# A two-layer transformer on one Trainium2 core: the written-out order of five engines and the map of PSUM banks, laid out anew

## The chip, the cores and the metric

The kernel runs on one core of one Trainium2 chip. The metric is the device time of one execution in microseconds, the median over several runs. The engines that matter are TensorE (PE in the rows), VectorE (DVE), ScalarE (ACT), GpSimd (POOL) and SyncE (SP), which issues all DMAs.

## What is computed

64 sequences of 128 tokens with 256 channels pass through four stages, each of the form x = x + f(layernorm(x)):

```
x = x + L0_xattn(norm(x), ctx)   # stage a: rotary retention over ctx, 16 heads of 16, decay instead of softmax, gated
x = x + L0_ffn(norm(x))          # stage b: token shift, sigmoid(xr @ W_r) * (relu(xk @ W_k)^2 @ W_v)
x = x + L1_xattn(norm(x), ctx)   # stage c: softmax attention over ctx with a key mask, 16 heads
x = x + L1_ffn(norm(x))          # stage d: silu(gate) * up, hidden width 768, then down
```

## The kernel before

The work is cut into 32 groups of two sequences. A group passes through a software pipeline over four passes of one loop body: pass k does the projections `q` and `k` of stage a for group n = k+1, the rest of a and the start of b for u = k, the end of b and stage c for j = k-1, and the end of c and stage d for i = k-2. The body is written out once for each engine as a fixed list of calls. Nothing is reordered at run time: each engine works its list from top to bottom, and each instruction waits on semaphores that count up. The passes for k from -1 to 1 and the last ones are unrolled, the others are a hardware loop.

Products are taken in three parts, high times high, high times low and low times high, so that every operand `x` exists as `x_hi` (written by ScalarE, mostly) and as `x_lo`, the remainder (written by VectorE or GpSimd). A call such as `a_q` issues the 8 matmuls with `x_hi`, the call `a_q_lo` the 4 with `x_lo`.

Calls that the change and the prediction speak of:

- On TensorE: `c_v_lo` (values of stage c, from `c_lo`), `a_q`, `a_k`, `b_key`, `d_down`, the transposes `c_y_T`, `a_q_T`, `a_k_T`, the attention products `a_attend` and `c_attend`.
- On VectorE: `a_rotate(n, 0)` and `a_rotate(n, 1)` (three instructions each, which read a bank and write `cd_p`), `c_y`, `c_values`, `b_k2`, `b_mixed`, `c_masks` (`mask_add` from `mask_row`), `a_decay` (eight in a pass), `b_shift`, and `b_xk_lo`, which GpSimd did before.
- On GpSimd: `ctx_lo` (writes `c_lo`; it waits until `c_v_lo` of the group before has read the old one), `a_rotated(n, 0)` and `(n, 1)` (write `ab_p`, for `a_q_T` and `a_k_T`), `b_xr_lo` (`cd_x_lo`), `c_xb`, `b_k2_lo`.

`a_attend(u, 1)` waits for the last of the `a_decay` calls. `BANK_ITEMS` gives for each of the eight PSUM banks the cyclic order of its users; a user waits until the one before it has been read.

Of the kernel before, what the change touches and what calls it, by code (L numbers as in the profile page):

```python
# [54 lines left out]
    "bank0": [["recept", 1], ["v", 0], ["gate", 0], ["rough3", 1], ["c_k", 0], ["c_score1", 1], ["a_out", 0],  # L55
        ["c_score7", 1]],
    "bank1": [["a_score1", 0], ["hidden0", 2], ["rough0", 1], ["rough6", 1], ["c_score3", 1], ["c_score6", 1]],
    "bank2": [["a_score2", 0], ["a_score5", 0], ["c_q", 1], ["rough5", 1], ["max_T", 1], ["hidden5", 2], ["q", -1],
        ["q_T", -1]],
    "bank3": [["c_out", 2], ["a_score7", 0], ["rough1", 1], ["hidden2", 2], ["c_score2", 1], ["a_y_T", 0], ["c_o_T0", 1],  # L60
        ["c_o1", 1], ["k", -1]],
    "bank4": [["mix", 1], ["a_score0", 0], ["a_score4", 0], ["hidden1", 2], ["hidden3", 2], ["c_score5", 1], ["x1_T", 0],
        ["key", 0]],
# [81 lines left out]
def build(nc, io):  # L145
    ctx = ExitStack()
    with ctx:
# [166 lines left out]
        def _(sp):  # L314
# [27 lines left out]
            def body(k):  # L342

                n = group(k + 1)
                i = group(k - 2)
                if n is not None:
                    load_x(n)
                    load_ctx(n)
                if i is not None:
                    store(i)  # L350
                if n is not None:
                    mask(n)
# [35 lines left out]
            mask(1)  # L388
# [10 lines left out]
        def _(pe):  # L399
# [464 lines left out]
            def body(k):  # L864
# [41 lines left out]
                if j is not None:  # L906
                    c_rough(j, 0)
                if i is not None:
                    d_hidden(i, 1)
                if u is not None:  # L910
                    a_o_T(u)
                if i is not None:
                    d_hidden_lo(i, 1)
                    d_hidden(i, 2)
                if j is not None:
                    c_rough(j, 1)
                if i is not None:
                    d_hidden_lo(i, 2)
                if u is not None:
                    c_k(u)  # L920
                if i is not None:
                    d_down(i, 0)
                if u is not None:
                    c_k_lo(u)
                if i is not None:
                    d_hidden(i, 3)
                    d_hidden_lo(i, 3)
                    d_down_lo(i, 0)
                    d_hidden(i, 4)
# [43 lines left out]
                if n is not None:
                    a_q(n)
                    a_q_lo(n)
                if i is not None:
                    d_down(i, 5)
                    d_down_lo(i, 5)
                if n is not None:
                    a_k(n)  # L980
# [29 lines left out]
        def _(act):  # L1010
# [170 lines left out]
            def body(k):  # L1181
# [4 lines left out]
                i = group(k - 2)  # L1186
                if beginning(k, 0):
# [60 lines left out]
                if j is not None:
                    qv_low(j)
                if i is not None:  # L1250
                    d_h_hi(i, 2)
# [4 lines left out]
                if j is not None:  # L1256
                    act.wait_ge(*S["c_kcols"].after(j))
# [691 lines left out]
```

## Time and profile before

| what | value |
|---|---|
| median of 3 runs | 1572.52 us (1570.97 to 1574.6) |
| the profiled execution's own time | 1574.02 us |
| its span | 1572.2 us |
| PE busy | 1504.4 us, 96% of the span |
| DVE busy | 1307.8 us, 83% |
| POOL busy | 1022.0 us, 65% |
| ACT busy | 944.4 us, 60% |

A busy share counts the time in which at least one instruction of the engine is in progress. Matmuls overlap one another, so what TensorE can do is read better from the spacing of their starts than from their durations. For the other engines the start-to-start distance of neighbours is also the better price of an instruction, since about 0.08 us of each instruction's record overlaps the next one.

### The profile page before, as it was taken

To read this page: it belongs to the slowest core of one execution; us is meant where nothing else is said; L and a number is where in the kernel's file an instruction comes from. 1 tells how busy PE (TensorE), PEld (TensorE's weight loads), DVE (VectorE), ACT (ScalarE), POOL (GpSimd) and SP (SyncE) were. 2 spreads that over 40 slices of the span, in tenths; PEclk is the share of its full clock that TensorE was granted. 3 is DMA by queue.
4 is the path that set the end of the run, shared out by engine and by line. 5 is a ranking of instruction groups with operands and counts; after the bars stand their busy time and mean duration, and the time that the engine had idled before them with its cause. 6 is when DMAs were issued, how large, how long until landed. Compare 5 with 4: busy or idle time off the path is not lost.

```text
span 1572.2 us, 51662 instructions
## 1 busy us (share of the span) xinstructions
PE 1504.4 (96%) x18050; PEld 1395.8 (89%) x18050; DVE 1307.8 (83%) x2713; ACT 944.4 (60%) x1811; POOL 1022.0 (65%) x1674
## 2 busy tenths in 40 slices
PE   5689999999999999999999999999999999999986
PEld 4669999999999999999999999999999999999976
DVE  5668898888898888889888889888888988888853
ACT  4356666566656566666656665656666665666552
POOL 4556676766676676667676667667666767666642
PEclk7789999999999999999999999999999999999998
DMA  6000000000000000000000000000000000000000
GB/s 218 1 15 16 20 20 20 19 8 20 13 20 20 20 7 20 13 20 20 20 19 8 20 13 20 20 20 7 20 13 20 20 20 20 7 20 13 8 8 15
DMA packets 29500, 33.19 MB, mean 21 GB/s; under 512 B 2272, under 2 KB 27168, under 8 KB 29344
## 3 DMA queue, kind: packets, MB, share of 16 engines
q1 hardware_dynamic: 29472, 32.81, 6.4%
q8 instruction: 18, 0.29, 0.1%
q14 instruction: 10, 0.08, 0.0%
HBM read 24.42 MB, written 8.39 MB: 21 GB/s over the span
## 4 chain that ended last, share of the span: by engine, by line
PE 74%; DVE 14%; issue 6%; ACT 3%; POOL 2%; DVEq 1%; DMA 1%; SPq 0%; POOLq 0%; ACTq 0%
PE bank L415 16%; PE bank L431 11%; PE bank L422 8%; PE bank L438 6%; PE bank L448 6%; PE bank L852 5%; PE bank L587 4%; PE bank L462 4%; DVE cd_p L1368 3%; PE bank L788 2%; DVE cd_p L1370 2%; PE bank L469 2%; PE bank L860 2%; PE bank L474 2%; DVE ab_t L1442 2%
## 5 line engine op out<-in xcount | busy, mean ns | idle before, releaser
L1775 POOL TENSOR_TENSOR h_lo<-cd_t,h_hi 128x256 fp32r<-128x256 f32 x192 | 172.7, 906 | 180.2 <-ACT h_hi L1159 180.2
L1475 DVE TENSOR_REDUCE mx<-bank 128x4 f32<-128x512 f32 x256 | 158.7, 682 | 41.7 <-PE bank L728 41.7
L1144 ACT ACTIVATE cd_p<-bank,kcols 128x512 f32<-128x512 f32 x256 | 185.3, 780 | 4.1 <-PE bank L770 2.0
L1404 DVE TENSOR_TENSOR ab_p<-bank,decay 128x512 f32<-128x512 f32 x256 | 161.5, 683 | 4.1 <-PE bank L587 2.0
L415 PE MATMUL bank<-cd_x_hi,d_gate_hi 128*128 128x256 f32 x384 | 106.6, 299 | 0.8 <-ACT cd_x_hi L1019 0.8
L852 PE MATMUL bank<-d_down_hi,h_hi 128*128 128x256 f32 x384 | 105.6, 297 | 0.0
L415 PE MATMUL bank<-cd_x_hi,d_up_hi 128*128 128x256 f32 x384 | 101.0, 283 | 0.0
L415 PE MATMUL bank<-cd_x_hi,d_up_lo 128*128 128x256 f32 x384 | 100.9, 284 | 0.0
L415 PE MATMUL bank<-cd_x_hi,d_gate_lo 128*128 128x256 f32 x384 | 100.7, 284 | 0.0
L852 PE MATMUL bank<-d_down_lo,h_hi 128*128 128x256 f32 x384 | 99.5, 281 | 0.0
L1507 DVE SCALAR_TENSOR_TENSOR cd_t<-cd_t,bank 128x256 f32<-128x256 f32 x192 | 79.8, 416 | 19.6 <-ACT cd_t L1152 15.5
L1159 ACT ACTIVATE h_hi<-cd_t 128x256 fp32r<-128x256 f32 x192 | 79.6, 414 | 24.1 <-DVE cd_t L1509 21.6
L1741 POOL TENSOR_TENSOR ab_p<-cd_p 128x512 f32<-128x512 f32 x64 | 83.2, 1299 | 12.8 <-DVE cd_p L1370 12.8
L1152 ACT ACTIVATE cd_t<-bank 128x256 f32<-128x256 f32 x192 | 73.3, 382 | 28.0 <-PE bank L422 18.4
L422 PE MATMUL bank<-cd_x_lo,d_gate_hi 128*128 128x256 f32 x384 | 88.3, 311 | 0.0
L1509 DVE TENSOR_TENSOR cd_t<-bank,cd_t 128x256 f32<-128x256 f32 x192 | 81.5, 425 | 6.6
L860 PE MATMUL bank<-d_down_hi,h_lo 128*128 128x256 f32 x384 | 79.7, 289 | 0.1
L852 PEld LDWEIGHTS bank<-d_down_hi,h_hi 128*128 128x128 f32 x384 | 72.4, 189 | 6.8 <-issue 6.7
L415 PEld LDWEIGHTS bank<-cd_x_hi,d_gate_hi 128*128 128x128 f32 x384 | 73.3, 191 | 5.4 <-issue 1.1
L422 PE MATMUL bank<-cd_x_lo,d_up_hi 128*128 128x256 f32 x384 | 77.8, 284 | 0.0
L587 PE MATMUL bank<-ab_p,ab_v 128*32 128x128 f32 x2048 | 70.0, 278 | 3.9 <-DVE ab_p L1404 3.3
L415 PEld LDWEIGHTS bank<-cd_x_hi,d_gate_lo 128*128 128x128 f32 x384 | 73.6, 192 | 0.0
(271 smaller groups left out, 5626.6 us busy)
## 6 DMA issues: line engine op xcount, KB each, us to landing
xin<-in_x SPq DMA_DIRECT2D x32, 256.0 KB, 2.7
cin<-in_ctx SPq DMA_DIRECT2D x32, 256.0 KB, 2.9
out_x<-cd_xb SPq DMA_DIRECT2D x32, 256.0 KB, 2.2
decay<-in_decay SPq DMA_DIRECT2D x1, 1024.0 KB, 7.1
d_gate_landed<-in_d_gate SPq DMA_DIRECT2D x1, 768.0 KB, 7.0
d_up_landed<-in_d_up SPq DMA_DIRECT2D x1, 768.0 KB, 8.6
d_down_landed<-in_d_down SPq DMA_DIRECT2D x1, 768.0 KB, 9.6
bias<-in_bias SPq DMA_DIRECT2D x1, 512.0 KB, 8.1
```

Source lines behind the costliest of these rows:

```text
L415: pe.matmul(bank[:, o * 256:(o + 1) * 256], w[:, c, col:col + P], x_hi[:, c, :], start=(o == 0 and c == 0 and w is W[n][0]), stop=False, s ...
L422: ins = pe.matmul(bank[:, o * 256:(o + 1) * 256], W[n][0][:, c, col:col + P], x_lo[:, c, :], start=False, stop=(c == NC - 1), skip_group_c ...
L431: pe.matmul(bank[:, s * D:(s + 1) * D], x_hi[:, c, s * P:(s + 1) * P], w[:, c, :], start=(s == 0 and c == 0 and w is W[n][0]), stop=False, ...
L438: ins = pe.matmul(bank[:, s * D:(s + 1) * D], x_lo[:, c, s * P:(s + 1) * P], W[n][0][:, c, :], start=False, stop=(c == NC - 1), skip_group ...
L448: ins = pe.transpose(bank[:, o:o + P], src[:, s * D + c * P:s * D + (c + 1) * P], ident[:])
L587: ins = pe.matmul(o[32 * g:32 * g + 32, (c * GS + s) * P:(c * GS + s + 1) * P], v, AB.p[:, g, c, par, :], start=(par == 0), stop=(par == 1 ...
L852: pe.matmul(acc[:, s * D:(s + 1) * D], h_hi[:, i % 2, s * P:(s + 1) * P], w, start=(i == 0 and s == 0 and w is w_hi), stop=False, skip_gro ...
L860: ins = pe.matmul(acc[:, s * D:(s + 1) * D], h_lo[:, i % 2, s * P:(s + 1) * P], w_hi, start=False, stop=(i == NHC - 1), skip_group_check=True)
L1144: act.activation(flat(CD.p[:, g]), bank[:], ACT.Exp, bias=kcols[:, s, 1:2], scale=kcols[:, s, 0:1]).then_inc(r.drained(f"c_score{4 * s + g ...
L1404: dve.tensor_tensor(AB.p[:, g].rearrange("k c a q -> k c (a q)"), bank[:].rearrange("k (c n) -> k c n", c=NC), decay[:].rearrange("k (c h) ...
L1475: dve.tensor_reduce(mx[:].rearrange("q (c g) s a -> q g s c a", g=4)[:, g, s], bank[:].rearrange("q (c a k) -> q c a k", c=NC, a=2), AX_X, ...
L1775: pool.tensor_tensor(h_lo[:, i % 2, :], CD.t1[:, half_], raw(h_hi[:, i % 2, :]), ALU.subtract).then_inc(S["d_h_lo"].sem, 1)
```

## The change

All operations are kept, and their number with them. What is new is the order of the calls on all engines, the bank of most items, and the engine of one call: `b_xk_lo` goes from GpSimd to VectorE. The diff cut to its core (the bank table shows two lines of each side, and most moves inside the lists are left out):

```diff
 BANK_ITEMS = {
-    "bank1": [["a_score1", 0], ["hidden0", 2], ["rough0", 1], ["rough6", 1], ["c_score3", 1], ["c_score6", 1]],
-    "bank5": [["k_T", 0], ["x3_T", 2], ["c_x_T", 1], ["rough2", 1], ["d_acc", 2]],
+    "bank1": [["a_score1", 0], ["a_score5", 0], ["c_k", 0], ["max_T", 1], ["hidden5", 2], ["c_v", 0]],
+    "bank5": [["q_T", 0], ["gate", 0], ["c_x_T", 1], ["rough3", 1], ["d_acc", 2]],
...
@@ vector
+            def b_xk_lo(u):
+                dve.wait_ge(*S["b_xk_hi"].after(u))
+                dve.tensor_tensor(flat(CD.k_lo), AB.qk[:, 0, :], raw(flat(CD.k_hi)), ALU.subtract).then_inc(S["b_xk_lo"].sem, 1)
...
+                if i is not None:
+                    low(i, "c_y_T", "c_y_hi", flat(CD.y[:, 1]), flat(CD.y[:, 0]))
+                if j is not None:
+                    b_k2(j)
...
-                    c_masks(u)
+                    b_xk_lo(u)
+                    c_values(u)
                 if n is not None:
                     a_rotate(n, 1)
-                if u is not None:
-                    c_values(u)
-                    b_k2(u)
-                if j is not None:
-                    low(j, "c_y_T", "c_y_hi", flat(CD.y[:, 1]), flat(CD.y[:, 0]))
@@ gpsimd
-            def b_xk_lo(u):
-                pool.wait_ge(*S["b_xk"].after(u))
-                pool.wait_ge(*S["b_xk_hi"].after(u))
-                pool.tensor_tensor(flat(CD.k_lo), AB.qk[:, 0, :], raw(flat(CD.k_hi)), ALU.subtract).then_inc(S["b_xk_lo"].sem, 1)
...
+                    b_xr_lo(j)
+                if i is not None:
+                    c_xb(i)
+                if u is not None:
+                    a_rotated(u, 1)
+                if j is not None:
                     b_k2_lo(j)
...
-                if u is not None:
-                    b_xk_lo(u)
-                if n is not None:
-                    a_rotated(n, 0)
-                if u is not None:
-                    b_xr_lo(u)
...
-                    a_rotated(n, 1)
-                if j is not None:
-                    c_xb(j)
+                    a_rotated(n, 0)
```

The first place is the turn of the loop on VectorE, from the second half of `c_y` (its last row writes `cd_qk`) to the head of the next pass. Before:

```order
L1498 TENSOR_TENSOR cd_qk<-bank,rz 128x256
L1470 TENSOR_SCALAR mask_add<-mask_row 128x256
L1368 TENSOR_TENSOR cd_p<-bank,rope 128x512
L1370 TENSOR_TENSOR cd_p<-bank,rope 128x256 x2
L1395 TENSOR_TENSOR cd_v<-bank,bias 128x32x16
L1451 TENSOR_TENSOR ab_t<-bank,ab_qk 128x512
L1337 TENSOR_TENSOR cd_y<-bank,cd_y 128x512
```

and now:

```order
L1496 TENSOR_TENSOR cd_qk<-bank,rz 128x256
L1442 TENSOR_TENSOR cd_k_lo<-ab_qk,cd_k_hi 128x512
L1389 TENSOR_TENSOR cd_v<-bank,bias 128x32x16
L1362 TENSOR_TENSOR cd_p<-bank,rope 128x512
L1364 TENSOR_TENSOR cd_p<-bank,rope 128x256 x2
L1331 TENSOR_TENSOR cd_y<-bank,cd_y 128x512
L1449 TENSOR_TENSOR ab_t<-bank,ab_qk 128x512
```

The subtraction that writes `cd_k_lo` has come in ahead of `c_values` (it writes `cd_v`) and of `a_rotate(n, 1)`; the mask row has gone to the middle of the pass, between the `a_decay` calls of the two sequences.

The second place is the turn of the loop on GpSimd, from `ctx_lo` to `b_k2_lo` (it writes `ab_y`). Before:

```order
L1722 TENSOR_TENSOR c_lo<-cin,c_hi 128x512
L1785 TENSOR_TENSOR cd_k_lo<-ab_qk,cd_k_hi 128x512
L1741 TENSOR_TENSOR ab_p<-cd_p 128x512
L1790 TENSOR_TENSOR cd_x_lo<-ab_t,cd_x_hi 128x512
L1741 TENSOR_TENSOR ab_p<-cd_p 128x512
L1734 TENSOR_TENSOR cd_xb<-x,bias 128x512
L1794 TENSOR_TENSOR ab_y<-ab_t,ab_y 128x512
```

and now (the loop's branch stands behind the second row):

```order
L1726 TENSOR_TENSOR c_lo<-cin,c_hi 128x512
L1745 TENSOR_TENSOR ab_p<-cd_p 128x512
L1789 TENSOR_TENSOR cd_x_lo<-ab_t,cd_x_hi 128x512
L1738 TENSOR_TENSOR cd_xb<-x,bias 128x512
L1745 TENSOR_TENSOR ab_p<-cd_p 128x512
L1793 TENSOR_TENSOR ab_y<-ab_t,ab_y 128x512
```

One row is gone, so that `a_rotated(n, 0)` follows `ctx_lo` directly, and `c_xb` now stands ahead of the second `a_rotated`.

The third place is TensorE around the second `c_attend` of a pass (`cd_p` against `cd_v`), in an unrolled pass. Before:

```order
L448 MATMUL bank<-ident,ab_t 128x128 x4
L860 MATMUL bank<-d_down_hi,h_lo 128x256 x2
L788 MATMUL bank<-cd_p,cd_v 32x128 x16
L438 MATMUL bank<-c_v_hi,c_lo 128x256 x4
L852 MATMUL bank<-d_down_hi,h_hi 128x256
```

and now:

```order
L852 MATMUL bank<-d_down_lo,h_hi 128x256
L788 MATMUL bank<-cd_p,cd_v 32x128 x16
L860 MATMUL bank<-d_down_hi,h_lo 128x256 x2
L438 MATMUL bank<-c_v_hi,c_lo 128x256 x4
L483 MATMUL bank<-ident,cd_t 128x128 x4
```

The last `d_down` and its low part now come ahead of `c_v_lo` (L438); in the looped passes `a_q` and `a_q_lo` do as well.

## Rows read from the trace of the kernel before

**Rows 1.** The page: busy us by engine, its share of the span, instructions.
```profile
PE 1504.4 (96%) x18050; PEld 1395.8 (89%) x18050; DVE 1307.8 (83%) x2713; ACT 944.4 (60%) x1811; POOL 1022.0 (65%) x1674
```

**Rows 2.** A window of one pass: busy us (count) of PE, PEld, DVE, ACT, POOL; granted clock.
```profile
780.00:826.40 46.40, 46.12 (x570) 43.03 (x564) 40.47 (x84) 29.06 (x56) 31.71 (x52) 1.00 0.05 17
```

**Rows 3.** Tile ab_k_lo: count, min/median/max ns, first and last start.
```profile
L1387 DVE TENSOR_TENSOR ab_k_lo<-bank,ab_k_hi x32: 657/692/694, 26.2 to 1465.5; 128x512 fp32r<-128x512 f32 x32
```

**Rows 4.** Timeline of PE in a steady pass: start us, us, operation.
```profile
811.98 0.28 PE L431 MATMUL bank<-c_out_lo,cd_y 128*128 128x256 f32 x1
812.44 0.74 PE L438 MATMUL bank<-c_out_hi,cd_y 128*128 128x256 f32 x4 [0.17 <-DVE cd_y L1337]
...
813.49 0.60 PE L448 MATMUL bank<-ident,ab_p 128*128 128x128 f32 x4
...
824.85 0.64 PE L422 MATMUL bank<-ab_y,c_q_hi 128*128 128x256 f32 x4
825.49 1.08 PE L587 MATMUL bank<-ab_p,ab_v 128*32 128x128 f32 x32
```

**Rows 5.** Timeline of DVE from the turn of the loop to the last a_decay.
```profile
807.73 0.68 DVE L1513 SCALAR_TENSOR_TENSOR cd_xb<-bank,cd_xb 128x512 f32<-128x512 f32 x1
808.33 0.24 DVE L1495 RECIPROCAL rz<-bank 128x16 f32<-128x16 f32 x1
...
808.95 0.38 DVE L1470 TENSOR_SCALAR mask_add<-mask_row 128x256 bf16<-128x256 int32 x1
809.25 0.68 DVE L1368 TENSOR_TENSOR cd_p<-bank,rope 128x512 f32<-128x512 f32 x1
...
810.51 0.67 DVE L1395 TENSOR_TENSOR cd_v<-bank,bias 128x512 f32<-128x512 f32 x1
811.11 0.67 DVE L1451 TENSOR_TENSOR ab_t<-bank,ab_qk 128x512 f32<-128x512 f32 x1
...
815.95 0.68 DVE L1458 SCALAR_TENSOR_TENSOR ab_p<-ab_t,bank 128x512 f32<-128x512 f32 x1
...
822.11 1.29 DVE L1404 TENSOR_TENSOR ab_p<-bank,decay 128x512 f32<-128x512 f32 x2
```

**Rows 6.** Timeline of POOL at the turn of the loop.
```profile
804.67 1.59 POOL L1722 TENSOR_TENSOR c_lo<-cin,c_hi 128x512 fp32r<-128x512 f32 x1 [0.63 <-ACT c_hi L1014]
...
807.89 1.29 POOL L1741 TENSOR_TENSOR ab_p<-cd_p 128x512 f32<-128x512 f32 x1 [0.18 <-DVE cd_p L1370]
809.13 1.35 POOL L1790 TENSOR_TENSOR cd_x_lo<-ab_t,cd_x_hi 128x512 fp32r<-128x512 f32 x1
```

**Rows 7.** Tiles ab_p and c_lo: min/median/max ns of one instruction.
```profile
L1418 DVE TENSOR_TENSOR ab_p<-ab_t,gn_rstd x32: 691/1222/1267, 49.3 to 1487.1; 128x512 f32<-128x512 f32 x32
...
L1722 POOL TENSOR_TENSOR c_lo<-cin,c_hi x32: 1274/1587/1595, 12.8 to 1454.9; 128x512 fp32r<-128x512 f32 x32
```

**Rows 8.** Timelines of DVE and POOL: the stretch of the normalisation of stage a.
```profile
790.24 1.22 DVE L1418 TENSOR_TENSOR ab_p<-ab_t,gn_rstd 128x512 f32<-128x512 f32 x1
...
789.73 2.33 POOL L1775 TENSOR_TENSOR h_lo<-cd_t,h_hi 128x256 fp32r<-128x256 f32 x2
```

**Rows 9.** Timelines of PE and DVE: spacing of matmul calls, and PE's end to DVE's start.
```profile
795.68 0.64 PE L438 MATMUL bank<-a_out_hi,ab_y 128*128 128x256 f32 x4
...
796.35 0.69 DVE L1431 TENSOR_TENSOR ab_xb<-bank,ab_xb 128x512 f32<-128x512 f32 x1 [1.24 <-PE bank L438]
...
803.27 0.74 PE L438 MATMUL bank<-c_v_hi,c_lo 128*128 128x256 f32 x4
803.85 0.28 PE L431 MATMUL bank<-a_q_hi,ab_x_hi 128*128 128x256 f32 x1
...
804.81 0.64 PE L438 MATMUL bank<-a_q_hi,ab_x_lo 128*128 128x256 f32 x4
805.29 0.28 PE L852 MATMUL bank<-d_down_hi,h_hi 128*128 128x256 f32 x1
805.77 0.40 PE L860 MATMUL bank<-d_down_hi,h_lo 128*128 128x256 f32 x2
```

More of the change, by code:

```diff
@@ L869, in body @@
                 i = group(k - 2)
+                if i is not None:
+                    c_y_T(i)
+                if j is not None:
+                    b_key_lo(j)
+                if u is not None:
+                    a_q_T(u)
                 if j is not None:
@@ L917, in body @@
                 if i is not None:
+                    d_hidden(i, 2)
                     d_hidden_lo(i, 2)
-                if u is not None:
-                    c_k(u)
-                if i is not None:
-                    d_down(i, 0)
-                if u is not None:
-                    c_k_lo(u)
-                if i is not None:
+                    d_hidden(i, 4)
                     d_hidden(i, 3)
                     d_hidden_lo(i, 3)
-                    d_down_lo(i, 0)
-                    d_hidden(i, 4)
+                    d_down(i, 0)
                 if j is not None:
@@ L932, in body @@
                 if i is not None:
-                    d_hidden_lo(i, 4)
+                    d_down_lo(i, 0)
                 if j is not None:
@@ L939, in body @@
                     d_down_lo(i, 1)
+                    d_hidden_lo(i, 4)
                     d_hidden(i, 5)
@@ L949, in body @@
                     a_out_lo(u)
+                if i is not None:
+                    d_down(i, 3)
+                    d_down_lo(i, 3)
                 if j is not None:
@@ L968, in body @@
                     d_down_lo(i, 4)
+                    d_down(i, 5)
+                if n is not None:
+                    a_q(n)
                 if j is not None:
                     c_attend(j, 1)
+                if i is not None:
+                    d_down_lo(i, 5)
+                if n is not None:
+                    a_q_lo(n)
                 if u is not None:
                     c_v_lo(u)
[L973 to L980, printed above, removed]
                 if j is not None:
@@ L983, in body @@
                 if n is not None:
-                    a_k_lo(n)
+                    a_k(n)
                 if u is not None:
                     b_key(u)
-                    b_key_lo(u)
-                if j is not None:
-                    c_y_T(j)
                 if n is not None:
-                    a_q_T(n)
+                    a_k_lo(n)
             pe.wait_ge(ident_in, 16)
@@ L1186, in body @@
                 i = group(k - 2)
+                if j is not None:
+                    b_xr_hi(j)
+                if i is not None:
+                    y_hi(i, CD, "c")
+                if j is not None:
+                    b_relu(j)
                 if beginning(k, 0):
@@ L1247, in body @@
                     d_th(i, 2)
[L1248 to L1251, printed above, removed]
+                    d_h_hi(i, 1)
                 if j is not None:
@@ L1275, in body @@
                 if j is not None:
-                    c_exp(j, 1, 0)
+                    osb(j, "c_o0", CD.o_sb[0])
+                if i is not None:
+                    d_h_hi(i, 5)
+                if j is not None:
                     c_exp(j, 1, 1)
@@ L1573, in body @@
                 if u is not None:
+                    a_decay(u, 0, 1)
                     a_decay(u, 0, 0)
@@ L1576, in body @@
                     a_decay(u, 0, 3)
-                    a_decay(u, 0, 1)
-                if i is not None:
-                    low(i, "x3_T", "d_x_hi", flat(CD.x_lo), flat(CD.x_hi))
                 if beginning(k, 0):
@@ L1583, in body @@
                     a_gate(u)
+                if j is not None:
+                    c_masks(j)
+                if i is not None:
+                    low(i, "x3_T", "d_x_hi", flat(CD.x_lo), flat(CD.x_hi))
                 if beginning(k, 0):
@@ L1588, in body @@
                     a_decay(u, 1, 1)
-                    a_decay(u, 1, 0)
+                    dve.wait_ge(*S["a_pv"].after(u))
+                    a_decay(u, 1, 3)
                 if j is not None:
@@ L1592, in body @@
                 if u is not None:
-                    a_decay(u, 1, 3)
+                    a_decay(u, 1, 0)
                     a_decay(u, 1, 2)
@@ L1629, in body @@
                     d_h(i, 3)
+                if u is not None:
+                    low(u, "a_y_T", "a_y_hi", flat(AB.y[:, 1]), flat(AB.y[:, 0]))
+                if i is not None:
                     d_h(i, 4)
                 if u is not None:
-                    low(u, "a_y_T", "a_y_hi", flat(AB.y[:, 1]), flat(AB.y[:, 0]))
                     residual(u, AB, "a")
@@ L1647, in body @@
                     b_shift(u)
+                if i is not None:
+                    d_x4(i)
                 if beginning(k, -1):
@@ L1652, in body @@
                     a_rotate(n, 0)
-                if i is not None:
-                    d_x4(i)
                 if j is not None:
@@ L1807, in body @@
                 if j is not None:
+                    b_xr_lo(j)
+                if i is not None:
+                    c_xb(i)
+                if u is not None:
+                    a_rotated(u, 1)
+                if j is not None:
                     b_k2_lo(j)
```

102 lines of the change are left out of this document (42 added, 60 removed), and 7 rows, old and new, of the table BANK_ITEMS.

## The prediction

> **What bounds the kernel now.** I read the page first: TensorE is busy for 96% of the span, VectorE for 83%, GpSimd for 65% [rows 1]. The tile `ab_k_lo`, written once in each pass, gives the length of a pass: (1465.5 - 26.2) / 31 = 46.43 us [rows 3]. A window as long as one pass shows TensorE busy for 46.12 of 46.40 us at full clock, VectorE for 40.47 [rows 2]. So the reader is to see a TensorE that works its list almost without a pause, and a gain can come only from its few waits. The timeline has them. The last `c_out` matmul starts at 811.98 and the first of `c_out_lo` at 812.44, where neighbours are 0.12 apart: about 0.34 us, put down to VectorE's `cd_y` [rows 4]. `c_q_lo` starts at 824.85 and the second `a_attend` at 825.49, 0.64 us, where four such matmuls take 0.48 [rows 4, 9]; part of that is a change of shape (32 such 32-column matmuls follow). With the short waits ahead of the scores I count 0.5 to 0.7 us of waiting in 46.43. That is all that any order can give back: 29 full passes (k = 2 to 30) by 0.7 is 20 us, 1.3%.
>
> The second thing to see is what sets those waits. From the turn of the loop to the last `a_decay` VectorE works nearly without a gap: from `b_k2` at 811.11 through `b_mixed` at 815.95 to the `a_decay` calls from 822.11 on, the last of which frees `a_attend` at 825.49 [rows 4, 5]. TensorE waits for VectorE there, though VectorE rests elsewhere in the pass.
>
> **The change part by part.** No operation is added or dropped, and the number of changes between matmul shapes in TensorE's list stays the same in my count, so TensorE's own work costs the same. Everything is in who is late for whom. I walk the steady pass, in the clock of the trace.
>
> *TensorE before the turn.* `c_v_lo` ran from 803.27 to 803.85. Now the last `d_down` (4 matmuls, 0.48), its low part (2, 0.24), `a_q` (8, 803.85 to 804.81, 0.96) and `a_q_lo` (4, 804.81 to 805.29, 0.48) come ahead of its end [rows 9]. 803.85 + 2.16 = about 806.05. `d_down_lo` then ends 0.96 earlier (`a_q_lo`, `c_v_lo`), at 805.1, where it had been at 806.0.
>
> *VectorE before the turn.* A consumer starts 0.03 us after the modelled end of the matmul it waits for, which is 0.19 after the next call could start: 795.68 + 0.64 = 796.32, VectorE at 796.35 [rows 9]. `d_x4` so starts at 805.1 + 0.2 = 805.3 and takes 0.60 (807.73 to 808.33), `a_rotate` 1.26 (809.25 to 810.51), `c_y` 0.62 (808.33 to 808.95) [rows 5]. VectorE is ready for `b_xk_lo` at 805.3 + 2.48 = 807.8.
>
> *GpSimd before the turn.* `ctx_lo` waits for `c_v_lo`: it starts at 806.05 + 0.2 or 0.3 = 806.3. It takes 1.59 us where it was, but its shortest case is 1.27 [rows 6, 7]; the instruction that follows it starts a few hundredths before its record ends, so GpSimd is free at 807.5 to 807.65 and goes on with `a_rotated(n, 0)`, 1.24 us (807.89 to 809.13) [rows 6], up to 808.8.
>
> *The collision.* Does `b_xk_lo` run beside it? It reads two SBUF tiles on VectorE. The trace has such pairs. The multiplication by `gn_rstd` takes 0.69 us in its shortest case and 1.22 in the median [rows 7]; at 790.24 it stood in the middle of the first of two `h_lo` calls of GpSimd (789.73 on), which took 2.33 us together [rows 8]. Each seems to wait until the other's whole instruction is done, in turn. By the Trainium skill, page "SBUF — State Buffer", section "Who interferes with whom", a VectorE instruction with two SBUF inputs and a GpSimd one that reads SBUF exclude each other for a whole instruction, whoever issues first. By that rule the trace agrees (0.69 against 1.22), and the sum below would be the same.
>
> VectorE comes at 807.8 and GpSimd's `a_rotated` is in progress since 807.5 to 807.65. So `b_xk_lo` waits until 808.75 and then takes 0.52 more (0.60 for a 512-column call, less the 0.08 of overlap). `c_values` 0.60 and `a_rotate(n, 1)` 1.26 [rows 5] follow: 808.75 + 0.52 + 0.60 + 1.26 = 811.13. VectorE's head of the next pass thus begins at 811.13, where it began at 811.11 [rows 5]. What the move of `c_masks` out of the turn saves (808.95 to 809.25, 0.30 us [rows 5]) and the swap of order gain, the wait has taken.
>
> *From the head to `a_attend`.* The same calls, plus `c_masks`, now between the two halves of `a_decay`: +0.30. From nothing to 0.15 of that may fall into small gaps of that stretch (an estimate: 11 us of calls, in which VectorE is never long idle). So the last `a_decay` is 0.15 to 0.3 us later than before, and TensorE's `a_attend` with it; I take 0.16. TensorE's wait at `c_out_lo` goes away (`cd_y` is written first of all now), but TensorE waits for VectorE later all the same: the saved 0.34 us turns into a longer wait at the scores and at `a_attend`. A smaller wait comes at `b_key_lo`, which needs `cd_k_lo`; it is inside the same slack.
>
> *The rest of the pass.* VectorE's large contention at `b_shift` and at the two gated products goes away (about 0.5 us each for the products [rows 7]). It lies in stretches where VectorE waits for TensorE anyway, so I cost it at nothing; that cover is VectorE's idle time, 46.40 - 40.47 = 5.9 us [rows 2]. With the spacings above I find every other operand of TensorE's list ready, the closest within 0.1 us: `c_scores` of the first sequence waits for the bank that the third hidden block leaves. First and last passes: the same chains with other neighbours, 2 us either way, an estimate.
>
> *Sum.* 29 x 0.16 = 4.6 us. Against the profiled execution 1574.0 + 4.6 = 1578.6; that run stands 1.5 us over the median of the runs, so 1572.5 + 4.6 = 1577.1. With 0.3 a pass it is 1581.
>
> **The rivals.**
>
> 1. *VectorE gets in first*, between `ctx_lo` and `a_rotated`. The margin is 0.15 to 0.3 us, which a slower start of `ctx_lo` could close. Then `a_rotated(n, 0)`, `b_xr_lo`, `c_xb` (it stands ahead of the second `a_rotated` now) and the second `a_rotated` end at 808.4 + 4 x 1.25 = 813.4. `a_k_T` needs the last; it started at 813.49 before [rows 4], and would go no earlier than 813.43. `b_mixed` then starts at 815.6, not at 815.95 [rows 5], and with 0.30 of `c_masks` less the gaps the pass is 0.15 us shorter: 29 x 0.15 = 4.4, 1568 us. For it: the bare closeness. Against it: both sides of the race start from TensorE's list, 0.96 us apart, so that it does not drift.
>
> 2. *No collision matters* (GpSimd delays nothing, or the two run side by side there). Then `a_rotate(n, 1)` waits only for `a_k_lo`, ends near 810.4, and the last `a_decay` is 0.45 to 0.5 us earlier: 29 x 0.48 = 14 us, 1558.5. Against it stand the rows with 1.22 us.
>
> 3. *A new wait in TensorE's middle stretch.* `d_hidden_lo(1)` now comes 1.5 us later than it did, the ScalarE calls behind it shift, and `c_scores` waits for the bank of hidden2. From 0.1 us of lateness on it counts in full; at 0.5 us a pass the time is 1572.5 + 29 x 0.5 = 1587.
>
> 4. *Nothing measurable*: the effects of 1 and of my forecast cancel, 1572 us.
>
> **How the numbers follow.** A measurement of this kernel tells 0.2%, 3.1 us, from no change. Forecast (collision, 0.1 to 0.3 us a pass lost): 0.42, of which a quarter stays within 3.1 us. Rival 1: 0.26, three fifths of it faster by more than 3.1. Rival 2, whole or in part: 0.14. Rival 3: 0.12. Rival 4: 0.06. Faster: 0.16 + 0.14 = 0.30. Slower: 0.32 + 0.12 = 0.44. The same: 0.10 + 0.10 + 0.06 = 0.26. The likeliest case alone spans 1575 to 1582; the range takes in rival 1 and most of 3: 1562 to 1585.
>
> **What would show it.** Right: passes of 46.6 us by `ab_k_lo`; the DVE record that writes `cd_k_lo` takes 1.4 to 1.6 us and ends with the `ab_p` call of GpSimd; `c_lo` takes 1.27; the two gated products take 0.69 each; the wait at `c_out_lo` is gone and TensorE's waits stand at the scores and `a_attend`. Wrong: `cd_k_lo` at 0.69 us on VectorE with passes under 46.3, which is rival 1 or 2, told apart by whether `a_k_T` is late; or a pause ahead of `c_scores`, rival 3.

## The result: 0.45% slower, a steady pass of 46.70 us for 46.45

| | before | after |
|---|---|---|
| median, us | 1572.41 (1570.97 to 1574.6, 4 runs) | 1579.99 (1579.23 to 1581.36, 4 runs) |
| ratio, 95% interval | | 1.0045 (1.0032 to 1.0057) |
| span of the profiled execution, us | 1572.2 | 1577.2 |
| one steady pass, us | 46.45 | 46.70 |

The pass is the mean distance of the starts of `ab_k_lo` over the 29 full passes; all runs below are measured so. 29 x 0.256 = 7.4 us, close to the difference of the medians, 7.6. (In the two profiled executions the first and last passes take 2.4 us off that: `ab_k_lo` starts 4.8 us earlier at first, and the next two passes and the end give about half of it back, so that the spans differ by 5.0. The runs of one kernel spread over 2 to 4 us, so this share isn't told from the medians.) The forecast was 1577.1.

The page of after, the window of one pass and four tiles. They answer to [rows 1, 2, 3, 7]:

```profile
PE 1498.6 (95%) x18050; PEld 1390.1 (88%) x18050; DVE 1283.4 (81%) x2745; ACT 947.5 (60%) x1811; POOL 935.8 (59%) x1642
```
```profile
769.38:816.08 46.70, 46.18 (x566) 43.00 (x565) 39.50 (x87) 29.15 (x56) 28.88 (x51) 1.00 0.05 17
```
```profile
L1381 DVE TENSOR_TENSOR ab_k_lo<-bank,ab_k_hi x32: 659/692/693, 21.4 to 1469.8; 128x512 fp32r<-128x512 f32 x32
...
L1412 DVE TENSOR_TENSOR ab_p<-ab_t,gn_rstd x32: 677/685/692, 46.7 to 1491.8; 128x512 f32<-128x512 f32 x32
...
L1442 DVE TENSOR_TENSOR cd_k_lo<-ab_qk,cd_k_hi x32: 673/1755/1758, 63.8 to 1507.7; 128x512 fp32r<-128x512 f32 x32
...
L1726 POOL TENSOR_TENSOR c_lo<-cin,c_hi x32: 1282/1300/1475, 13.7 to 1460.7; 128x512 fp32r<-128x512 f32 x32
```

VectorE is busy for less of a pass (39.50 us for 40.47) and GpSimd too (28.88 for 31.71), and still the pass is longer. The old collisions are gone: the gated product takes 0.69 us and not 1.22, `c_lo` 1.30 and not 1.59. One new collision stands in every steady pass (28 of the 32 records, all but the first three and the last): `cd_k_lo` on VectorE takes 1.755 us in the median and 1.758 at most, for a call that takes 0.673 in its shortest case.

VectorE's timeline at the turn, up to the last `a_decay` (start us, us, operation). It answers to [rows 5]:

```profile
805.81 0.69 DVE L1511 SCALAR_TENSOR_TENSOR cd_xb<-bank,cd_xb 128x512 f32<-128x512 f32 x1
...
807.96 0.42 DVE L1496 TENSOR_TENSOR cd_qk<-bank,rz 128x256 f32<-128x256 f32 x1
808.30 1.75 DVE L1442 TENSOR_TENSOR cd_k_lo<-ab_qk,cd_k_hi 128x512 fp32r<-128x512 f32 x1
809.98 0.68 DVE L1389 TENSOR_TENSOR cd_v<-bank,bias 128x512 f32<-128x512 f32 x1
...
811.84 0.68 DVE L1331 TENSOR_TENSOR cd_y<-bank,cd_y 128x512 fp32r<-128x512 f32 x1
...
822.15 0.28 DVE L1468 TENSOR_SCALAR mask_add<-mask_row 128x256 bf16<-128x256 int32 x1
822.35 0.69 DVE L1331 TENSOR_TENSOR cd_x_lo<-bank,cd_x_hi 128x512 fp32r<-128x512 f32 x1
822.95 1.28 DVE L1398 TENSOR_TENSOR ab_p<-bank,decay 128x512 f32<-128x512 f32 x2
```

GpSimd's at the same place. It answers to [rows 6]:

```profile
806.96 1.30 POOL L1726 TENSOR_TENSOR c_lo<-cin,c_hi 128x512 fp32r<-128x512 f32 x1 [4.67 <-PE bank L438]
808.22 1.29 POOL L1745 TENSOR_TENSOR ab_p<-cd_p 128x512 f32<-128x512 f32 x1
809.47 1.76 POOL L1789 TENSOR_TENSOR cd_x_lo<-ab_t,cd_x_hi 128x512 fp32r<-128x512 f32 x1
```

`a_rotated(n, 0)` (writes `ab_p`) begins at 808.22, VectorE's `cd_k_lo` at 808.30, 0.08 us too late. `cd_k_lo` waits until 809.5 and then does its own work, while the next call of GpSimd waits for it in turn (1.76 us for 1.30).

TensorE at three places (`b_key_lo`, `a_scores` behind `a_v_lo`, the second `a_attend` behind `c_q_lo`), where [rows 4] stand for before:

```profile
809.39 0.60 PE L448 MATMUL bank<-ident,cd_qk 128*128 128x128 f32 x4
810.11 0.75 PE L422 MATMUL bank<-cd_k_lo,b_k_hi 128*128 128x256 f32 x4
...
812.91 0.28 PE L431 MATMUL bank<-c_out_lo,cd_y 128*128 128x256 f32 x1
813.02 0.63 PE L438 MATMUL bank<-c_out_hi,cd_y 128*128 128x256 f32 x4
...
816.81 0.63 PE L438 MATMUL bank<-a_v_hi,c_lo 128*128 128x256 f32 x4
817.81 0.51 PE L462 MATMUL bank<-ab_qv_hi,ab_k_hi 32*128 32x256 f32 x8 [0.36 <-issue]
...
825.59 0.64 PE L422 MATMUL bank<-ab_y,c_q_hi 128*128 128x256 f32 x4
826.26 1.08 PE L587 MATMUL bank<-ab_p,ab_v 128*32 128x128 f32 x32
```

The wait ahead of `c_out_lo` is gone (0.11 from start to start). In its place four transposes ahead of `b_key_lo` take 0.72 us where they need 0.36, because `b_key_lo` waits for `cd_k_lo`; and from the first `a_v_lo` to the scores it is 1.00 us, where four such matmuls take 0.48 (it was 0.74 before, 817.07 - 816.33).

### The profile page after: what moved, and what is told of

It is laid out like the page before. It is cut to its first block, busy times and chain, and to the rows that moved or that the text cites. A ratio compares the mean times of both kernels' runs of the same rounds, so it can differ in the third digit from the quotient of the medians.

```text
span 1577.2 us, 51279 instructions
## 1 busy us (share of the span) xinstructions
PE 1498.6 (95%) x18050; PEld 1390.1 (88%) x18050; DVE 1283.4 (81%) x2745; ACT 947.5 (60%) x1811; POOL 935.8 (59%) x1642
## 4 chain that ended last, share of the span: by engine, by line
PE 77%; DVE 15%; issue 4%; POOL 2%; ACT 1%; DMA 1%; SPq 0%; DVEq 0%; POOLq 0%; ACTq 0%
PE bank L415 16%; PE bank L431 13%; PE bank L422 9%; PE bank L448 6%; PE bank L438 6%; PE bank L852 5%; PE bank L587 4%; PE bank L462 4%; DVE cd_k_lo L1442 3%; PE bank L788 2%; PE bank L860 2%; PE bank L469 2%; PE bank L474 2%; DVE ab_t L1436 1%; PE bank L721 1%
## 5 line engine op out<-in xcount | busy, mean ns | idle before, releaser
L1779 POOL TENSOR_TENSOR h_lo<-cd_t,h_hi 128x256 fp32r<-128x256 f32 x192 | 141.0, 735 | 164.0 <-ACT h_hi L1156 161.4
L1141 ACT ACTIVATE cd_p<-bank,kcols 128x512 f32<-128x512 f32 x256 | 191.6, 777 | 22.6 <-PE bank L770 22.6
L1726 POOL TENSOR_TENSOR c_lo<-cin,c_hi 128x512 fp32r<-128x512 f32 x32 | 41.8, 1305 | 144.6 <-PE bank L438 138.0
L1784 POOL TENSOR_TENSOR cd_k_lo<-cd_qk,cd_k_hi 128x512 fp32r<-128x512 f32 x32 | 41.5, 1296 | 83.3 <-ACT cd_k_hi L1119 83.3
L860 PE MATMUL bank<-d_down_hi,h_lo 128*128 128x256 f32 x384 | 85.2, 303 | 0.1
L1493 DVE RECIPROCAL rz<-bank 128x16 f32<-128x16 f32 x64 | 16.3, 254 | 84.0 <-PE bank L483 84.0
L1331 DVE TENSOR_TENSOR ab_y<-bank,ab_y 128x512 fp32r<-128x512 f32 x64 | 44.0, 688 | 46.2 <-ACT ab_y L1076 43.8
L422 PE MATMUL bank<-cd_x_lo,d_gate_hi 128*128 128x256 f32 x384 | 80.1, 290 | 0.0
```

The source lines that it names most:

```text
L422: ins = pe.matmul(bank[:, o * 256:(o + 1) * 256], W[n][0][:, c, col:col + P], x_lo[:, c, :], start=False, stop=(c == NC - 1), skip_group_c ...
L860: ins = pe.matmul(acc[:, s * D:(s + 1) * D], h_lo[:, i % 2, s * P:(s + 1) * P], w_hi, start=False, stop=(i == NHC - 1), skip_group_check=True)
L1141: act.activation(flat(CD.p[:, g]), bank[:], ACT.Exp, bias=kcols[:, s, 1:2], scale=kcols[:, s, 0:1]).then_inc(r.drained(f"c_score{4 * s + g ...
L1779: pool.tensor_tensor(h_lo[:, i % 2, :], CD.t1[:, half_], raw(h_hi[:, i % 2, :]), ALU.subtract).then_inc(S["d_h_lo"].sem, 1)
```

## The experiments

Each row was timed beside the kernel before on the same chip. "New order" is the changed kernel with one edit, "old order" the kernel before with one.

| label | base, edit | median, us | ratio (95%) | pass, us |
|---|---|---|---|---|
| x1_values_first | new, `c_values` ahead of `b_xk_lo` | 1571.34 | 0.9988 (0.9979 to 0.9997) | 46.33 |
| x2_xk_before_cy | new, `b_xk_lo` ahead of `c_y` | 1562.67 | 0.9931 (0.9917 to 0.9945) | 46.13 |
| x3_xk_gpsimd_early | new, `b_xk_lo` on GpSimd, early | 1558.52 | 0.9907 (0.9892 to 0.9922) | 45.96 |
| x4_masks_in_idle | new, `c_masks` where VectorE is idle | 1578.86 | 1.0036 (1.0023 to 1.0050) | 46.68 |
| x5_both | x3 and x4 together | 1558.40 | 0.9902 (0.9887 to 0.9917) | 45.97 |
| x6_masks_after_values | new, `c_masks` behind `c_values` | 1600.21 | 1.0175 (1.0161 to 1.0189) | 47.39 |
| x7_masks_before_xk | new, `c_masks` ahead of `b_xk_lo` | 1618.03 | 1.0286 (1.0272 to 1.0300) | 47.97 |
| y1_before_xk_dve | old, `b_xk_lo` on VectorE | 1626.17 | 1.0339 (1.0325 to 1.0353) | 48.15 |
| y3_before_masks_middle | old, `c_masks` behind `a_gate` | 1573.87 | 1.0007 (0.9998 to 1.0016) | 46.52 |
| y5_before_masks_clear | old, `c_masks` two calls later | 1567.38 | 0.9960 (0.9946 to 0.9973) | 46.28 |
| y6_before_xk_dve_masks_clear | old, y1 and y5 together | 1594.39 | 1.0136 (1.0120 to 1.0151) | 47.13 |

**What the collision costs: x1, x2, x3.** My theory was that of the prediction: the wait of `b_xk_lo` for GpSimd's `a_rotated(n, 0)` sets the turn, and the turn sets the pass. The rivals: the wait is covered, or the loss is that of the mask row.

```diff
@@ x1_values_first
+                    c_values(u)
                     b_xk_lo(u)
-                    c_values(u)
```

> The changed kernel with one swap on VectorE: c_values ahead of b_xk_lo. Collision theory: b_xk_lo still waits for GpSimd's a_rotated(n, 0), but c_values (0.60 us) is done meanwhile; the record that writes cd_k_lo falls from 1.76 to about 1.15 us. VectorE reaches the next pass 0.60 earlier, of which 0.34 counts (behind that ab_qv_lo waits for ScalarE, since b_key_lo on TensorE is as late as before): pass 46.36 us, 1580.0 - 29 x 0.34 = 1570. Rival (the new order of TensorE or the banks cost the 0.26 us a pass, VectorE's turn does not): pass 46.7, 1580. Rival (the mask row between the decays is the whole cost): 1580.

```diff
@@ x2_xk_before_cy
+                if u is not None:
+                    b_xk_lo(u)
                 if j is not None:
                     c_y(j, 1)
                 if u is not None:
-                    b_xk_lo(u)
                     c_values(u)
```

> The changed kernel with b_xk_lo ahead of c_y(1) on VectorE, so that it comes while GpSimd is still in ctx_lo and gets in between ctx_lo and a_rotated(n, 0): the case of the prediction's first rival, made on purpose. If it is so, the cd_k_lo record takes about 1.1 us and ends 0.6 behind ctx_lo, a_rotated(n, 0) takes about 1.8 us. Rival 1 as predicted: the second a_rotated then ends too late for a_k_T, which starts about 0.4 us later than it could; a pass of 46.3 us, 1568. Collision theory with the numbers of the trace of after: the second a_rotated ends 0.2 us before a_k_T wants it, the pass is bound by ab_qv_lo as with the swap of c_values: 46.36, 1570. If the pair does not exclude itself: cd_k_lo 0.69 us and a pass under 46.2.

```diff
@@ x3_xk_gpsimd_early: scalar
+                    b_xk_hi(u)
                     osb(j, "c_o1", CD.o_sb[1])
...
                     ctx_hi(n)
-                    b_xk_hi(u)
@@ gpsimd (b_xk_lo as in the kernel before)
+                if u is not None:
+                    b_xk_lo(u)
                     ctx_lo(n)
@@ vector
-                    b_xk_lo(u)
                     c_values(u)
```

> The changed kernel with b_xk_lo back on GpSimd, ahead of ctx_lo, where GpSimd has been idle for 4.7 us, and b_xk_hi on ScalarE ahead of the copy of c_o1, so that it is ready. VectorE's turn loses 1.68 us, a_rotate(n, 1) then waits for a_k_lo; b_key_lo no longer waits (0.28). Collision theory: last a_decay 0.6 us earlier, pass 46.1, 1580 - 29 x 0.59 = 1563, which beats both kernels. Rival (TensorE's order or the banks): 1580, at best 1572 by the wait of b_key_lo alone.

VectorE at the turn of x1, then of x2, and GpSimd's call that x2's `cd_k_lo` meets:

```profile
805.11 0.68 DVE L1389 TENSOR_TENSOR cd_v<-bank,bias 128x512 f32<-128x512 f32 x1
805.71 1.16 DVE L1442 TENSOR_TENSOR cd_k_lo<-ab_qk,cd_k_hi 128x512 fp32r<-128x512 f32 x1
```
```profile
800.30 1.13 DVE L1442 TENSOR_TENSOR cd_k_lo<-ab_qk,cd_k_hi 128x512 fp32r<-128x512 f32 x1
```
```profile
799.58 1.30 POOL L1727 TENSOR_TENSOR c_lo<-cin,c_hi 128x512 fp32r<-128x512 f32 x1 [4.68 <-PE bank L438]
800.84 1.73 POOL L1746 TENSOR_TENSOR ab_p<-cd_p 128x512 f32<-128x512 f32 x1
```

In x1 `b_key_lo` on TensorE is as late as in the changed kernel, so the run shows VectorE's share alone. `c_values`, which reads only one SBUF operand beside its bank, runs in the time in which `b_xk_lo` would wait: the record shrinks by 0.6 us, and 0.37 of that reaches the pass (a wait for ScalarE's `ab_qv_hi` takes the rest). In x2 VectorE comes while GpSimd is in `c_lo`, goes next, and it is `ab_p` that waits. The pass is 0.57 us shorter; I had expected 0.34. The 0.20 beyond x1 comes by way of TensorE: `b_key_lo` waits less for `cd_k_lo` and starts 30.33 us after the last `a_attend` where x1 has 30.52, and ScalarE's `ab_qv_hi` and VectorE's `ab_qv_lo` come 0.19 earlier with it. The gate that I feared, `a_k_T` behind a late second `ab_p`, makes that transpose only about 0.1 us late. In x3 no call at the turn contends. GpSimd's timeline there, and the VectorE call that waits:

```profile
795.40 1.30 POOL L1785 TENSOR_TENSOR cd_k_lo<-ab_qk,cd_k_hi 128x512 fp32r<-128x512 f32 x1 [3.62 <-ACT cd_k_hi L1090]
796.66 1.29 POOL L1722 TENSOR_TENSOR c_lo<-cin,c_hi 128x512 fp32r<-128x512 f32 x1
797.91 1.28 POOL L1741 TENSOR_TENSOR ab_p<-cd_p 128x512 f32<-128x512 f32 x1
```
```profile
799.09 0.69 DVE L1363 TENSOR_TENSOR cd_p<-bank,rope 128x512 f32<-128x512 f32 x1 [0.61 <-PE bank L438]
```

VectorE now waits 0.61 us for TensorE at the turn, so the turn no longer sets the pass. The pass is 45.96 us, where I had expected 46.1, and 1558.5 us beats both kernels. The 0.74 us that x3 gains isn't the collision's alone: `b_xk_hi` was moved too, and TensorE's wait at `b_key_lo` is gone with it. So the new order with that one subtraction elsewhere is 0.48 us a pass shorter than the old one, and with the subtraction in its place 0.26 longer. (The old order with the edit of x3 was not tried, nor the new map of the banks by itself.)

**What the mask row costs: x4, x5.** The prediction took 0.16 us a pass for `c_masks` between the halves of `a_decay`.

```diff
@@ x4_masks_in_idle
-                    c_masks(j)      # between the halves of a_decay
...
+                if u is not None:
+                    c_masks(u)
                 if j is not None:
                     c_y(j, 0)
```

> The changed kernel with the mask row (c_masks) made a pass ahead, at the place where VectorE has been idle for 2.6 us, ahead of c_y(0), and no longer between the a_decay calls. It took 0.20 us of spacing there. If VectorE's chain from the turn to the last a_decay sets the pass, it counts in full: pass 46.50, 1580 - 29 x 0.20 = 1574. If the mask row is the whole difference to before: 46.44, 1572.4. If VectorE's chain is not what sets the pass: 1580.

> The fastest version so far (the changed kernel with b_xk_lo on GpSimd ahead of ctx_lo, and b_xk_hi earlier on ScalarE) with c_masks ahead of the first c_y, where both VectorE and GpSimd have room. The mask row takes 0.20 us between the a_decay halves there; behind it a_decay of the second half would then wait for the first a_attend, which leaves 0.04: a pass of 45.92 us against 45.96, 1557 us against 1558.5. If the mask row counts in full, 45.76, 1552.5.

x4 gave back 0.025 us, close to the nothing that I had given for the case that VectorE's chain does not set the pass. x1 speaks against that reading, and the trace has another. VectorE in x4, at the place that the mask row has left:

```profile
821.88 0.68 DVE L1331 TENSOR_TENSOR cd_x_lo<-bank,cd_x_hi 128x512 fp32r<-128x512 f32 x1
822.66 1.29 DVE L1398 TENSOR_TENSOR ab_p<-bank,decay 128x512 f32<-128x512 f32 x2
```

The second half of `a_decay` starts 0.10 us behind the end of the call ahead of it, where neighbours overlap by 0.08: it waits for the first `a_attend` on TensorE, which reads the tile that `a_decay` writes. The mask row filled that wait. x5 repeats it on the fastest order: no gain (45.97 for 45.96).

**The parts alone, and a theory that fell: x6, x7, y1, y3.** I then held two things: each us on VectorE's turn counts in full, and the 0.30 us of the mask row are all its own work. (Only the added lines are shown; `c_masks` is taken out of its old place in each run that moves it, and y1 takes `b_xk_lo` from GpSimd.)

```diff
@@ x6_masks_after_values
                     b_xk_lo(u)
                     c_values(u)
+                    c_masks(u)
@@ x7_masks_before_xk
+                    c_masks(u)
                     b_xk_lo(u)
                     c_values(u)
@@ y1_before_xk_dve
                     c_y(j, 1)
                 if u is not None:
+                    b_xk_lo(u)
                     c_masks(u)
@@ y3_before_masks_middle
                     a_gate(u)
+                if j is not None:
+                    c_masks(j)
```

> The changed kernel with c_masks (0.30 us) back at the turn, one place behind b_xk_lo and c_values, where VectorE waits for nothing. If each us of VectorE's turn counts in full: a pass of 46.70 + 0.30 - 0.03 = 46.97 us, 1587.5 us. Rival (the turn has slack, and the changed kernel is slow for another reason): 46.70, 1580.

> The changed kernel with c_masks at the turn, but directly ahead of b_xk_lo. If b_xk_lo's record of 1.76 us is 1.15 us of waiting for GpSimd's a_rotated(n, 0) and then its own 0.6, the mask row fits into the waiting and costs nothing: b_xk_lo begins 0.30 later, its record takes 1.46 us and ends at the same place, a pass of 46.68 us, 1579 us. If instead the two run slowly side by side, the record stays near 1.76 and the row costs its 0.30: 46.97, 1587.5.

> The kernel before with one part of the change: b_xk_lo on VectorE, directly behind the second c_y, all other orders as before. In the trace of before VectorE reaches that place 44.48 us into the pass and GpSimd's a_rotated(n, 0) runs from 43.43 to 44.67. My theory (the call costs VectorE its own 0.6 us plus what is left of GpSimd's call, 0.2 us, and nothing on the turn covers it): b_xk_lo's record takes 0.8 to 0.9 us, GpSimd's cd_x_lo behind it about 1.75, and a pass goes from 46.45 to 47.2 us: 1594 us. Rival (the move itself is cheap, since GpSimd is relieved of 1.5 us; what the changed kernel lost comes from elsewhere): 1572 to 1577 us. Also possible: the two engines take turns more than once and VectorE loses 1.2 us, 1607.

> The kernel before with the other part that VectorE's turn got: c_masks behind a_gate, between the two halves of a_decay, for the group one pass on; nothing else is changed. My theory now (0.30 us less on the turn, 0.02 to 0.05 us more in the middle, because the second half of a_decay waits for the first a_attend there in any case): a pass of 46.20 us, 1565 us, and the wait at c_out_lo shrinks by 0.3. The theory on record in the prediction (0.16 of the 0.30 is paid in the middle): 46.31 us, 1568.5. Rival (the turn is not what TensorE waits for): within 0.05 us a pass, 1571 to 1574.

All four missed my theory, x7 by 1.3 us a pass. (y3 came out at 1573.9 us, inside the 1571 to 1574 of its rival; y5 below tells why that rival is wrong all the same.) Its VectorE and its GpSimd at the turn:

```profile
827.34 1.36 DVE L1468 TENSOR_SCALAR mask_add<-mask_row 128x256 bf16<-128x256 int32 x1
828.62 1.77 DVE L1442 TENSOR_TENSOR cd_k_lo<-ab_qk,cd_k_hi 128x512 fp32r<-128x512 f32 x1
```
```profile
827.25 1.30 POOL L1744 TENSOR_TENSOR ab_p<-cd_p 128x512 f32<-128x512 f32 x1
828.50 1.33 POOL L1788 TENSOR_TENSOR cd_x_lo<-ab_t,cd_x_hi 128x512 fp32r<-128x512 f32 x1
829.80 1.75 POOL L1737 TENSOR_TENSOR cd_xb<-x,bias 128x512 f32<-128x512 f32 x1
```

The mask row has one SBUF input, and yet it waits for GpSimd's `ab_p` to end (1.36 us for 0.28). It doesn't fill the wait of `b_xk_lo`, it has a wait of its own; and when it is done, GpSimd's `cd_x_lo` has got in, and `b_xk_lo` waits for a second whole call. The same is seen in the other three, in VectorE's mask row of x6, y1 and y3 and GpSimd's call beside it in y1 and y3:

```profile
821.62 0.78 DVE L1468 TENSOR_SCALAR mask_add<-mask_row 128x256 bf16<-128x256 int32 x1
822.33 0.68 DVE L1362 TENSOR_TENSOR cd_p<-bank,rope 128x512 f32<-128x512 f32 x1
```
```profile
831.98 0.78 DVE L1448 TENSOR_TENSOR cd_k_lo<-ab_qk,cd_k_hi 128x512 fp32r<-128x512 f32 x1
832.68 1.38 DVE L1474 TENSOR_SCALAR mask_add<-mask_row 128x256 bf16<-128x256 int32 x1
```
```profile
832.17 1.74 POOL L1790 TENSOR_TENSOR cd_x_lo<-ab_t,cd_x_hi 128x512 fp32r<-128x512 f32 x1
```
```profile
821.90 0.63 DVE L1470 TENSOR_SCALAR mask_add<-mask_row 128x256 bf16<-128x256 int32 x1
```
```profile
821.09 1.28 POOL L1729 TENSOR_TENSOR ab_xb<-xin,bias 128x512 f32<-128x512 f32 x1
```

Start to start, the mask row costs 0.71 us in x6, 1.28 in x7, 1.30 in y1 and 0.55 in y3. With these numbers the passes come out: x6 46.70 + 0.71 - 0.02 = 47.39 (measured 47.39); x7 46.70 + 1.28 - 0.02 = 47.96 (47.97); y1 46.45 + 0.70 + 1.30 - 0.30 = 48.15 (48.15). So of the two things the first held to 0.01 us in these three runs, which all add to the turn: each us added to VectorE's turn counts in full. Of what is taken off it only a part does, since other waits come forward (0.37 of 0.60 us in x1, at most 0.74 of 1.68 in x3). The second thing fell. In y3 the row stands in the middle: TensorE's first `a_attend` comes 0.34 us earlier in the pass, but from there to the second it is 4.92 us where it was 4.53, so that 0.39 of the row's 0.55 count and the gain is spent.

**The new theory put to the test: y5, y6.** It says that the mask row is dear only beside GpSimd.

```diff
@@ y5_before_masks_clear (y6: and b_xk_lo as in y1)
                     a_decay(u, 1, 0)
                 if j is not None:
+                    c_masks(j)
                     low(j, "c_x_T", "c_x_hi", ...)
```

> The kernel before with c_masks moved as in the run that put it behind a_gate, but two calls later, behind the second a_decay of the second half, where GpSimd rests. New theory: the mask row shuts GpSimd out and is shut out by it, as a call with two SBUF inputs is, although it has only one; alone it takes 0.20 us. It took 0.30 at the turn of before (a call of GpSimd ended in it) and 0.55 behind a_gate (beside GpSimd's ab_xb). At the new place: record 0.28, next start 0.20 later, the last a_decay 0.15 to 0.2 us earlier than before, a pass of 46.28 us, 1568 us. If the mask row does not contend with GpSimd and its place was not what cost, the pass stays at 46.45 to 46.52 as it did with the row behind a_gate, 1573 us.

> The kernel before with b_xk_lo on VectorE directly behind the second c_y, and c_masks not behind it but in the clear stretch between the a_decay calls. New theory: what made the run with both at the turn so dear (48.15 us a pass) was that the mask row, itself shut out by GpSimd, let GpSimd's cd_x_lo go first and waited 1.1 us for it. Without it b_xk_lo costs 0.70 us of the turn, the mask row gives back 0.30 there and takes 0.20 in the middle: a pass of 46.45 + 0.70 - 0.30 + 0.10 = 46.95 us, 1587 us. If it was b_xk_lo alone, the pass stays near 48, 1618 to 1622 us.

VectorE in y5, and GpSimd beside it:

```profile
819.35 0.28 DVE L1470 TENSOR_SCALAR mask_add<-mask_row 128x256 bf16<-128x256 int32 x1
819.55 0.69 DVE L1337 TENSOR_TENSOR ab_y<-bank,ab_y 128x512 fp32r<-128x512 f32 x1
```
```profile
817.26 1.28 POOL L1728 TENSOR_TENSOR ab_xb<-xin,bias 128x512 f32<-128x512 f32 x1
819.89 1.31 POOL L1779 TENSOR_TENSOR cd_k_lo<-cd_qk,cd_k_hi 128x512 fp32r<-128x512 f32 x1 [1.35 <-ACT cd_k_hi L1122]
```

Record 0.28, next start 0.20 later, a pass of 46.28: as expected, and two calls further down the list than y3 the same edit gains 0.4% instead of nothing. y6 has no mask row behind `b_xk_lo`, and the pass falls from 48.15 to 47.13: most of y1's loss was the second collision. It stayed 0.18 over the expected 46.95, and the trace shows most of that. I hadn't counted that TensorE reaches `b_key_lo` and waits there for `cd_k_lo`; ScalarE's calls behind it come later, and so does the VectorE call that waits for their `ab_qv_hi`:

```profile
816.70 0.74 PE L422 MATMUL bank<-cd_k_lo,b_k_hi 128*128 128x256 f32 x4 [0.78 <-DVE cd_k_lo L1448]
```
```profile
819.03 0.68 DVE L1337 TENSOR_TENSOR cd_y<-bank,cd_y 128x512 fp32r<-128x512 f32 x1
819.75 1.41 DVE L1378 SCALAR_TENSOR_TENSOR ab_qv_lo<-bank,cols,ab_qv_hi 128x512 fp32r<-128x512 f32 x2
```

`ab_qv_lo` starts 0.73 us behind `cd_y`, where it was 0.60 before: 0.13 of the 0.18. Another 0.03 is the mask row in the middle, for which y5 shows 0.13 a pass (46.45 - 0.30 + 0.13 = 46.28) and I had put 0.10. No run was made to part them.

## Why the prediction was right, and which of its sizes were not

**TensorE before the turn**: right. In the changed kernel all times stand 0.52 us later on the trace's clock (the second `a_attend` of the pass before starts at 826.26 - 46.70 = 779.56, against 825.49 - 46.45 = 779.04). `c_v_lo` was to end at 806.05 + 0.52 = 806.57, and the next call starts at 806.56.

**VectorE before the turn**: right in number (`b_xk_lo` at 807.8 + 0.52 = 808.32, measured 808.30), and half right in reason. `d_x4` starts at 805.81, when TensorE's `d_down_lo` frees it, but also exactly when VectorE is through with `b_shift`. The two pairs of calls of `b_shift`, before and then after:

```profile
803.48 1.24 DVE L1442 SCALAR_TENSOR_TENSOR ab_qk<-ab_t,cols,xs 128x256 f32<-128x256 f32 x2
804.65 1.90 DVE L1442 SCALAR_TENSOR_TENSOR ab_t<-ab_t,cols,xs 128x256 f32<-128x256 f32 x2
```
```profile
804.21 0.88 DVE L1436 SCALAR_TENSOR_TENSOR ab_qk<-ab_t,cols,xs 128x256 f32<-128x256 f32 x2
805.00 0.88 DVE L1436 SCALAR_TENSOR_TENSOR ab_t<-ab_t,cols,xs 128x256 f32<-128x256 f32 x2
```

In the old order the profile shows no wait of VectorE from 802.75 to the head of the pass, and `d_x4` started at 807.73, long after `d_down_lo` (806.0). So the prediction's step "It lies in stretches where VectorE waits for TensorE anyway, so I cost it at nothing" was wrong for `b_shift`: that contention was part of the turn. Start to start `b_shift` takes 1.39 us less now; with its collision kept, VectorE would have come 1.4 us later, and the earlier `d_down_lo` would have brought nothing. That both ways lead to the same time, within 0.01 us, is luck.

**The collision**: the mechanism was right, in each steady pass; its size was too small by 0.19 us (a record of 1.755 us, where I had given 1.4 to 1.6). `c_lo` starts 0.40 us after the next TensorE call begins, and I had taken 0.25; that makes GpSimd's call 0.14 later, and the rest is 0.05 of release. The head of the pass was to come at 811.13 + 0.52 = 811.65 and came at 811.84. So the turn costs +0.21 and not +0.02.

The account of the turn: counted from the last `a_attend`, VectorE starts the second `c_y` after 28.40 us (807.96 - 779.56), where it was 29.57 (808.61 - 779.04), so 1.17 earlier. That is the 1.39 of `b_shift` less 0.22, by which `b_shift` itself starts later. `b_xk_lo` takes 1.68, `c_masks` gives 0.30 back: 1.68 - 0.30 - 1.17 = +0.21.

**`c_masks` in the middle**: wrong by its size and wrong in its reason. The step "I take 0.16" measured 0.025 (x4). The row is not a call of 0.30 us: it takes 0.20 alone, and the 0.30 of [rows 5] held 0.10 of waiting for GpSimd. And the 0.20 lay in a wait for the first `a_attend`. Head of the pass to the second `a_attend`: 14.38 us before, 14.42 now. So the turn was 0.19 dearer than I had it and the stretch behind it 0.10 cheaper (0.04, where 0.14 was the rest of my 0.16): 0.21 + 0.04 = 0.25 us a pass. The likeliest case, 1575 to 1582 us, came true, helped by luck: the two errors have opposite signs and half cancel.

The Trainium skill, page "SBUF — State Buffer", section "Who interferes with whom", says that `tensor_scalar`, except in the form that also writes out its accumulator, can enter the modes that use both pairs of ports and then contends with GpSimd, if its operands meet the conditions. I had used that section for the two-input call alone. The runs agree with it: 1.36 us beside GpSimd, 0.28 without. That the mask row runs in such a mode is seen in no row, only in the wait.

**Where the gain went.** TensorE's wait of 0.34 us at `c_out_lo` is gone, as predicted, and TensorE waits elsewhere: 0.36 at `b_key_lo` (I had called it a smaller wait inside the slack; it is a whole one, but VectorE's chain would have held TensorE at the scores anyway: x1 leaves this wait as it is and still gains 0.37) and 0.26 more than before ahead of the scores. 0.36 + 0.26 - 0.34 = 0.28, about the 0.26 of a pass.

**The rivals.** Rival 1 (VectorE gets in first) didn't happen, but by 0.08 us only, not by the 0.15 to 0.3 that I gave it. x2 made it happen: 1562.7 us, not 1568, since `a_k_T` came only 0.1 us late. Rival 2 (no collision) is nearest to x3, 1558.5 us; it was to give 1558.5, but that the two agree so closely is luck, since x3 also takes the call itself off VectorE. Rival 3, a wait ahead of `c_scores`, didn't happen: TensorE's step to them is 0.2 us, as at every other change of shape.

## What to carry to other kernels

When a call goes from GpSimd to VectorE, write down for its new place every VectorE call from SBUF to SBUF, those with one input too, and what GpSimd is doing then. One such call costs up to a whole GpSimd call, and a second directly behind it costs another: put calls that read PSUM ahead of them (x1, 0.5% under the changed kernel), or move the call a few places to where GpSimd rests (y5, 0.4% under the kernel before), or give it back to GpSimd ahead of its queue (x3, 1.4% under the changed kernel). An order made to avoid overlaps is only as good as its margins: 0.08 us decided here, the same way in every steady pass.

## What the runs showed of the hardware

- A VectorE call with two SBUF inputs and a GpSimd call exclude each other: `cd_k_lo` took 0.67 us alone, 0.77 when it came near the end of one (y1, y6) and 1.13 to 1.77 when it came earlier in it. The GpSimd call queued behind it took 1.73 to 1.76 for 1.30. They take turns: whoever waits is served next, even where the other engine has its next call ready.
- A `tensor_scalar` of 256 columns, int32 to bf16 and SBUF to SBUF, took 0.20 us from start to start, where a 256-column call that reads a bank takes 0.33 (the pair of `a_rotate`). It waited for GpSimd's calls too: 0.55 to 1.30 us beside them. That it holds GpSimd up in turn shows only as 1.33 us for 1.30 in the call behind it (x7).
- From the modelled end of the last matmul to the start of the call that waits for it, VectorE took 0.03 us [rows 9], GpSimd 0.23 (last `c_v_lo` matmul from 806.45 for 0.28, `c_lo` at 806.96). Behind a VectorE call GpSimd took only 0.08 (y1: `cd_p` ends at 830.84, `ab_p` starts at 830.92).
- A race once lost was lost in every steady pass: `cd_k_lo` took 1.75 to 1.76 us in each of 28, though it came only 0.08 to 0.10 us behind GpSimd's call in each.
